# Expert weights in paired transfers: up weights two units ahead of the second weights instead of one

### What is the reference?

```python
x = x + jnp.tanh(g_xattn[0]) * _L0_xattn_ref(_layernorm(x), ctx_2048, mask)
x = x + jnp.tanh(g_ffn[0]) * _L0_ffn_ref(_layernorm(x), ...)
x = x + jnp.tanh(g_xattn[1]) * _L1_xattn_ref(_layernorm(x), ctx_2048, ctx_2048)
x = x + jnp.tanh(g_ffn[1]) * _L1_ffn_ref(_layernorm(x), ...)
...
# L0_ffn: 8 experts, 256 -> 1024 -> 256
h = jax.nn.gelu(jnp.einsum('nd,edf->enf', x, w1) + b1[:, None, :])
expert_out = jnp.einsum('enf,efd->end', h, w2) + b2[:, None, :]
out = jnp.einsum('ne,end->nd', comb, expert_out)
...
# L1_ffn: 64 experts, 256 -> 176 -> 256, and a shared one of 352
h = jax.nn.silu(jnp.einsum('th,eih->tei', x, experts_w1))
y = jnp.einsum('tei,ehi->teh', h, experts_w2)
routed_out = jnp.einsum('teh,te->th', y, combine)
```

### What was edited?

The up weights of units 0 and 1 are transferred first, each with a semaphore of its own. Pair v then holds the second weights of unit v and the up weights of unit v+2, and the last two transfers hold second weights alone. A slot of the ring waits for the up products of unit v-10 instead of v-11.

```diff
--- before.py
+++ after.py
@@ -59,6 +59,9 @@
 CATCH_UP, LEAD = 7, 2
 
 
+UP_AHEAD = 2
+
+
 def split_by(v):
 
     if v >= FIRST1:
@@ -84,7 +87,7 @@
     return v + 1 if v < FIRST1 else v + 3
 
 
-def flamingo_kernel(nc, pack, b2, w_first, w_pairs, w_last, w_sh_up, w_sh_down, out):
+def flamingo_kernel(nc, pack, b2, w_ups, w_pairs, w_downs, w_sh_up, w_sh_down, out):
     with ExitStack() as stack:
         def sb(name, shape, dt=F32):
             return stack.enter_context(nc.sbuf_tensor(name, shape, dt))
@@ -176,7 +179,7 @@
 
         first_in, second_in, gate1_in, b2_in, sh_up_in, sh_down_in, stored = (
             sem(n) for n in ("first_in", "second_in", "gate1_in", "b2_in", "sh_up_in", "sh_down_in", "stored"))
-        first_up_in = sem("first_up_in")
+        first_ups_in = [sem(f"first_ups_in{v}") for v in range(UP_AHEAD)]
         pair_in = [sem(f"pair_in{s}") for s in range(PAIR_SLOTS)]
         const_ready, vec, gains_ready = (sem(n) for n in ("const_ready", "vec", "gains_ready"))
         mean_done, xc_ready, var_ready, rstd_ready, xt_ready, sums_ready = (
@@ -202,7 +205,7 @@
         ctx_tg_ready, x_saved, x_final = sem("ctx_tg_ready"), sem("x_saved"), sem("x_final")
 
         def up_of(v):
-            return weights_sb[:, (v - 1) % PAIR_SLOTS, 0:UP].rearrange("p (k f) -> p k f", k=KD)
+            return weights_sb[:, (v - UP_AHEAD) % PAIR_SLOTS, 0:UP].rearrange("p (k f) -> p k f", k=KD)
 
         def down_of(v):
             return weights_sb[:, v % PAIR_SLOTS, UP:UP + DOWN]
@@ -213,17 +216,18 @@
         def _(sp):
             def load_pair(v):
 
-                if v >= PAIR_SLOTS - 1:
-                    sp.wait_ge(up_done, ups_through(v - PAIR_SLOTS + 1))
+                if v >= PAIR_SLOTS - UP_AHEAD:
+                    sp.wait_ge(up_done, ups_through(v - PAIR_SLOTS + UP_AHEAD))
                 if v >= PAIR_SLOTS:
                     sp.wait_ge(w_lo, v - PAIR_SLOTS + 1)
-                if v < UNITS - 1:
+                if v < UNITS - UP_AHEAD:
                     sp.dma_start(weights_sb[:, v % PAIR_SLOTS], w_pairs[v]).then_inc(pair_in[v % PAIR_SLOTS], 16)
                 else:
-                    sp.dma_start(down_of(v), w_last).then_inc(pair_in[v % PAIR_SLOTS], 16)
+                    sp.dma_start(down_of(v), w_downs[v - UNITS + UP_AHEAD]).then_inc(pair_in[v % PAIR_SLOTS], 16)
 
             sp.dma_start(packed[:, X_T:CTX_T], pack[:, X_T:CTX_T]).then_inc(first_in, 16)
-            sp.dma_start(up_of(0).rearrange("p k f -> p (k f)"), w_first).then_inc(first_up_in, 16)
+            for v in range(UP_AHEAD):
+                sp.dma_start(up_of(v).rearrange("p k f -> p (k f)"), w_ups[v]).then_inc(first_ups_in[v], 16)
             for v in range(FIRST1):
                 load_pair(v)
             sp.dma_start(packed[:, GATE1:PACK], pack[:, GATE1:PACK]).then_inc(gate1_in, 16)
@@ -284,10 +288,11 @@
             def up(v):
                 task = ups_through(v) - 1
                 dst = free_bank(task)
-                if v == 0:
-                    pe.wait_ge(first_up_in, 16)
+                if v < UP_AHEAD:
+                    pe.wait_ge(first_ups_in[v], 16)
                 else:
-                    pe.wait_ge(pair_in[(v - 1) % PAIR_SLOTS], 16 * ((v - 1) // PAIR_SLOTS + 1))
+                    came = v - UP_AHEAD
+                    pe.wait_ge(pair_in[came % PAIR_SLOTS], 16 * (came // PAIR_SLOTS + 1))
                 for c in range(CHUNKS):
                     for k in range(KD):
                         if v == 0 and c == 0:
@@ -860,8 +865,8 @@
     gains = np.concatenate([a["g_xattn"], a["g_ffn"]])
-    shared = {"b2": a["L0_ffn_b2"], "w_first": w_up[0], "w_last": w_down[-1],
-              "w_pairs": np.concatenate([w_up[1:], w_down[:-1]], axis=2), "w_sh_up": w_sh_up, "w_sh_down": w_sh_down}
+    shared = {"b2": a["L0_ffn_b2"], "w_ups": w_up[:UP_AHEAD], "w_downs": w_down[-UP_AHEAD:],
+              "w_pairs": np.concatenate([w_up[UP_AHEAD:], w_down[:-UP_AHEAD]], axis=2), "w_sh_up": w_sh_up, "w_sh_down": w_sh_down}
```

More of the change, by code:

```diff
@@ L879 @@
     out = nc.dram_tensor("out_x", (S, D), F32, kind="ExternalOutput").ap()
-    flamingo_kernel(nc, args["in_pack"], args["in_b2"], args["in_w_first"], args["in_w_pairs"], args["in_w_last"],
+    flamingo_kernel(nc, args["in_pack"], args["in_b2"], args["in_w_ups"], args["in_w_pairs"], args["in_w_downs"],
                     args["in_w_sh_up"], args["in_w_sh_down"], out)
```

### What does the profiler show before the change?

How to read it: one execution, slowest core, us unless ns; L and a number is a source line. 1 busy time by engine, 2 the same in 40 slices (tenths; PEclk the granted TensorE clock), 3 DMA queues, 4 the chain that set the end, 5 groups by cost and what they waited for, 6 DMA issues and landing times.

```text
span 148.6 us, 2934 instructions; the slowest of 8 cores (147.9 to 148.6 us)
## 1 busy us (share of the span) xinstructions
PE 143.0 (96%) x1110; PEld 136.3 (92%) x1110; DVE 111.3 (75%) x197; ACT 92.6 (62%) x169; POOL 5.1 (3%) x15
## 2 busy tenths in 40 slices
PE   7979999999999999979999999999999999999992
PEld 8869999989999999977999999999999999999992
DVE  0447999878898687867689987776777776777762
ACT  3147966656767768387659876556666556666330
POOL 2101400000000000010100000000000000000000
PEclk9999999999999999999999999999999999999999
DMA  3999999999999999999999999999999999300001
GB/s 116 241 289 322 331 342 326 326 333 353 342 324 368 326 327 333 335 346 351 329 342 349 337 337 326 309 340 337 309 329 355 335 331 352 149 0 0 4 0 35
DMA packets 6509, 41.74 MB, mean 281 GB/s; under 512 B 728, under 2 KB 1248, under 8 KB 1760
## 3 DMA queue, kind: packets, MB, share of 16 engines
q1 hardware_dynamic: 6336, 41.36, 83.7%
q10 hardware_dynamic: 160, 0.20, 0.4%
HBM read 41.42 MB, written 0.13 MB: 280 GB/s over the span
## 4 chain that ended last, share of the span: by engine, by line
PE 70%; DMA 19%; SPq 5%; DVE 2%; ACT 1%; issue 1%; DVEq 0%; ACTq 0%
PE ps_up L297 34%; DMA sh_down_sb<-in_w_sh_down 19%; PE ps_o L334 14%; PE ps_o L336 7%; PE ps_up L265 3%; SPq L229 2%; SPq L230 2%; PE ps_up L309 2%; PE ps_o L323 1%; PE ps_o L325 1%; PE ps_o L324 1%; SPq L221 1%; PE ps_up L357 1%; DVE sh_split L613 1%; PE ps_m L453 1%
## 5 line engine op out<-in xcount | busy, mean ns | idle before, releaser
L297 PE MATMUL ps_up<-xt,weights_sb 128*128 128x128 f32 x592 | 71.8, 275 | 0.0
L297 PEld LDWEIGHTS ps_up<-xt,weights_sb 128*128 128x128 f32 x592 | 69.1, 192 | 0.9
L608 DVE TENSOR_TENSOR split<-weights_sb,split 128x1024 fp32r<-128x1024 f32 x38 | 46.3, 1220 | 1.4 <-ACT split L482 1.1
L482 ACT ACTIVATE split<-weights_sb 128x1024 fp32r<-128x1024 f32 x38 | 40.0, 1057 | 3.1 <-DMA weights_sb<-in_w_pairs 3.1
L334 PE MATMUL ps_o<-split,hid_hi 128*128 128x512 f32 x84 | 32.0, 415 | 0.0
L618 DVE TENSOR_TENSOR hid_lo<-hid,hid_hi 128x512 fp32r<-128x512 f32 (+1 forms) x38 | 26.0, 685 | 1.0 <-ACT hid_hi L492 0.5
L515 ACT ACTIVATE act_sb<-ps_up 128x512 f32<-128x512 f32 x21 | 12.5, 596 | 19.3 <-PE ps_up L297 19.3
L504 ACT ACTIVATE hid<-ps_up,packed 128x128 f32<-128x128 f32 x60 | 17.1, 370 | 11.2 <-PE ps_up L297 11.2
L679 DVE TENSOR_TENSOR hid<-act_sb,comb_t 128x512 f32<-128x512 f32 x21 | 14.5, 692 | 12.8 <-ACT act_sb L515 12.8
L336 PE MATMUL ps_o<-split,hid_lo 128*128 128x256 f32 x84 | 23.5, 280 | 0.0
L323 PE MATMUL ps_o<-split,hid_hi 128*128 128x256 f32 x68 | 20.4, 300 | 0.0
(11 more groups left out here) (152 smaller groups left out, 85.6 us busy)
## 6 DMA issues: line engine op xcount, KB each, us to landing
weights_sb<-in_w_pairs SPq DMA_DIRECT2D x37, 1024.0 KB, 27.8
sh_up_sb<-in_w_sh_up SPq DMA_DIRECT2D x1, 768.0 KB, 29.2
weights_sb<-in_w_first SPq DMA_DIRECT2D x1, 512.0 KB, 6.0
weights_sb<-in_w_last SPq DMA_DIRECT2D x1, 512.0 KB, 23.5
sh_down_sb<-in_w_sh_down SPq DMA_DIRECT2D x1, 384.0 KB, 28.4
packed<-in_pack ACTq DMA_DIRECT2D x1, 190.0 KB, 3.6
packed<-in_pack SPq DMA_DIRECT2D x1, 128.0 KB, 3.4
out_x<-x_rows SPq DMA_DIRECT2D x1, 128.0 KB, 1.7
```

Of the source, the lines that this page charges most:

```text
L297: m = nc.tensor.matmul(dst[:, c * S:(c + 1) * S], up_of(v)[:, k, c * P:(c + 1) * P], (xr_t if v == 0 else xt)[:, k, :], start=k == 0, stop ...
L482: nc.scalar.activation(split[:, v % SPLIT_SLOTS, 0, :], down_of(v), ACT.Copy).then_inc(w_hi, 1)
L608: nc.vector.tensor_tensor(split[:, slot, 1, :], down_of(v), split[:, slot, 0, :].bitcast(F32), ALU.subtract).then_inc(w_lo, 1)
```

### How long did it take before?

| | |
|---|---|
| device time, median of 3 | 150.52 us |
| span of the profiled execution | 148.6 us (cores 147.9 to 148.6) |
| TensorE busy | 143.0 us (96%) |
| VectorE busy | 111.3 us (75%) |
| ScalarE busy | 92.6 us (62%) |
| longest wait in the list of TensorE's waits | 0.8 us |
| weights and inputs read | 41.42 MB, 280 GB/s over the span |
| granted TensorE clock, medians of the dies | 0.999 and 1.000 |

### What was predicted before the run?

The prediction took TensorE, busy 143.0 of 148.6 us, to set the end. Its terms were 0 + 0.2 us at the first layer's end and nothing later, giving 150.7 us, range 150.2 to 151.5.

### What happened to the run time?

The edit cost 0.93% of the run time.

The changed kernel took 152.13 us, the median of 4 runs (151.32 to 152.34), against 150.48 us for the kernel before (150.35 to 150.89). The ratio is 1.0093, with a 95% interval of 1.0074 to 1.0112: slower. In a second comparison the same changed kernel took 151.11 us (10 runs, 150.85 to 151.70) beside 150.55 us: ratio 1.0037, interval 1.0015 to 1.0058. It is slower in both, by 1.65 and by 0.56 us. The ratios and ranges here leave out a few executions near 171 us, in which the cores of one die had a lower granted clock. The kernel is the same in both comparisons, so two things ask for an account: why it is slower, and why by such different amounts.

A forecast was written before the change was run, and what follows sets the result against it.

The forecast's parts named there:

- Up weights that come earlier buy nothing: On TensorE, busy 143.0 of 148.6 us: no wait for weights is listed, so earlier up weights gain nothing.
- The ring's later release costs nothing: Transfers may start one unit, some 3.2 us, later, but are queued 27.8 us before landing, so the stream doesn't run dry.
- The second weights land 1.6 us later: In the weight stream at some 330 GB/s: 512 KB more ahead make second and shared weights land about 1.6 us later.
- ScalarE's idle 1.1 us per unit absorbs that: First layer, pair 15: landing 1.6 us late, it is read some 0.5 us later, which ScalarE's idle time absorbs.
- the shared split's end at 64.9: On VectorE: shared second weights landing at 63.0 are split by 64.9, still ahead of the add at 65.12.
- Pair 16 costs 0.2 us: Landing near 66.2, its 1.06 us ScalarE copy moves the normalised half's copy from 67.01 to 67.2 to 67.3.
- The strongest way to the other side: Thinner margins of pairs 9 to 15, or a slower-stream core, delay split and normalisation 1 us or more: 151.6 us; slower 0.25.

### Why was the prediction wrong?

The main cause of the measured outcome: the second weights and the shared weights land later behind the 512 KB that now go first, and instructions of ScalarE and VectorE that need none of these weights stand behind their splits. In the changed kernel the stretch from the first gelu to the statistics behind the first layer's last add took 51.94 us on the mean core, where it had taken 50.88, and the next stretch, to the first score sum, 3.17 instead of 2.88; the rest of the kernel, 80 us, stayed. Most of the loss in the first stretch came through TensorE, which waited for adds of VectorE that stood behind late splits: it ended its last product of the first layer 0.92 us later. With the adds put ahead of the splits and the shared split moved away, the first of these stretches was 50.90 to 50.93 us on all eight cores of the profiled execution, with the weights still late; by the times, 0.43 us between the two kernels stayed even so. With a useless transfer of 512 KB put behind pair 8 in the kernel before, the old pairing and the old ring rule kept, it took 151.14 us. That is the size of the loss at a stream as fast as before's (0.63 us, against 0.56 us for the changed kernel when it was measured again, at 151.11 us).

Point by point:

- Up weights that come earlier buy nothing: right. TensorE waited for no weights before or after.
- The ring's later release costs nothing: right. With that rule alone the kernel took 150.62 us, against 150.51.
- The second weights land 1.6 us later: right within a microsecond. Pair 16 was read 2.4 us later in the first profile (65.01 to 67.38, mean of the cores) and 1.1 us later in the second (to 66.09). The forecast had 66.2. The first of these executions also had a slower stream between 20 and 40 us, 335.5 against 343.0 GB/s; at 343 GB/s that is 7.5 x 20 / 343 = 0.44 us of lateness more. The Trainium skill, page "DMA: Bandwidth & Descriptors", section "Bandwidth", states about 358 GB/s for each of the two cores that share a memory domain when both stream; the rates here lie 4 to 6% under it.
- "ScalarE's idle 1.1 us per unit absorbs that": this step failed. ScalarE's idle time does absorb ScalarE's own wait; the forecast followed only the copies and left out VectorE, where the split of pair 15 stands ahead of an add that TensorE needs (and that of pair 9 ahead of an earlier one). At these two places TensorE idled 0.51 and 0.58 us on the slowest core, each put its later work back by some 0.8 us, and together they are the 1.6 us that this core lost in the first stretch. The forecast also put the shared split's end at 64.9, just ahead of the add at 65.12, from a landing near 61.4, and took 0.2 us as margin enough. The shared weights were read at 62.0 on the mean core before and at 64.0 after (63.1 in the second comparison), and on four of the eight cores of the first profile the split that followed put the last add back by 0.1 to 0.6 us more.
- The step rested on one core. The timeline read was that of core 5, where the waits for pairs summed to 0.6 us. The page's own row for the split said 3.1 us of waiting for transfers, since the page was of core 0. On core 0 the shared weights were already 1.58 us behind ScalarE in the kernel before:

```profile
63.30 0.85 ACT L487 ACTIVATE sh_split<-sh_down_sb 128x768 fp32r<-128x768 f32 x1 [1.58 <-DMA sh_down_sb<-in_w_sh_down]
64.16 1.28 ACT L548 ACT_TABLE_LOAD   x1
65.90 1.06 ACT L482 ACTIVATE split<-weights_sb 128x1024 fp32r<-128x1024 f32 x1 [0.45 <-DMA weights_sb<-in_w_pairs]
```

  The forecast's margins didn't exist there: the shared split already held up the last add, the stretch from the first gelu to the statistics was 51.08 us instead of 50.85, and the page's section 4 put 19% of the span on a wait for the transfer of the shared second weights. The time of the kernel is that of the slowest core, so the core with the latest transfers decides, not the typical one.
- Pair 16 costs 0.2 us: right mechanism, and a size between the two profiles. The stretch to the score sums grew by 0.29 us on the mean core and by up to 0.60 us in the first, by 0.08 us in the second. The forecast had only ScalarE's copy of the normalised half behind it; VectorE's half of the split stands ahead of the sums too.
- The strongest way to the other side was named rightly, thin margins on a core with a slow stream, at 151.6 us; it came true. Anything slower had been given 0.25, and the range ended at 151.5, below the 152.13 us of the comparison.

The Trainium skill says on its page "PSUM — Partial Sum Buffer", section "Engine vs sequencer instructions", that the queues of ScalarE and VectorE are strict FIFO. By that rule a late operand delays all that stands behind it, needed or not. The trace agrees: the add at 62.66 us on core 6 directly follows the split that began at 61.52 and waited for late weights.

Not settled: why the four executions of the first comparison were slower than all ten of the second. The one that was traced had the slower stream and later weights, so the 1.1 us between the two medians are traced to later weights and no further. Nor is it known where the 0.43 us between the two kernels with the other order on VectorE go.

### What carries over to other kernels?

When a change moves bytes ahead in a stream that never rests, list everything behind them that some engine reads with less time in hand than the move takes away (here 1.1 to 2.4 us), and follow each engine's order from the reader on: the cost is in what stands behind the late operand, not in the reader. Take the margins from the core with the latest transfers; the eight cores of the kernel before read the same pair at times that differ by 1.7 us (64.19 to 65.90). An operand that isn't needed soon should not have its preparation ahead of work that is. And when a late operand reaches the critical path in two ways, closing one of them can gain nothing clear of the noise: with the adds alone moved the kernel took 150.95 us, against 151.11.

### What did the runs show of the hardware?

The same kernel's stream ran at 332 to 341 GB/s per core between 20 and 40 us in one execution and at 339 to 346 in another. The changed kernel spread over 150.85 to 152.34 us in its 14 runs; the kernel before, which waits less for its weights, took 150.20 to 150.89 us in 46 of 47 runs of the later comparisons, and 151.69 in the other. With the ring's later release SyncE's longest wait ahead of an issue grew from 12.1 to 15.1 us without later weights: a transfer of 1024 KB still landed 26.1 us after its issue, and pair 16 was read at 64.72 us, against 65.01.
